# Up sums of a gated MLP copied out of PSUM by ScalarE, with a shorter ring of second weights

## The edit

ScalarE gets a new piece, `empty_up`, at the fifth place of each MLP block: it copies the up sum with its bias from PSUM to one of two new buffers `up`. TensorE waits for this copy (`emptied`) and no longer for VectorE's multiply. VectorE multiplies two SBUF tiles. The ring of second weights has two buffers, and each is filled one block later; the tile of zeros for clearing the routing tables is half as wide, and repeated twice as often in the same transfers.

```diff
--- before.py
+++ after.py
@@ -23,7 +23,7 @@
 
 PAIRS = [(c, g) for g in range(KD) for c in range((g * SW) // P, ((g + 1) * SW - 1) // P + 1)]
 NV = len(PAIRS) * P
-STAGES = 3
+STAGES, STAGES2 = 3, 2
 ROOMS = 3
 BEGIN = 22
 CLEARS = 8
@@ -170,6 +170,11 @@
     return sum(2 if kind == MLP else 1 for kind, _ in ORDER[:n])
 
 
+def ups_before(n):
+
+    return sum(1 for kind, _ in ORDER[:n] if kind == MLP)
+
+
 def weights_due(n):
 
     return [q for q in range(len(EXPERTS))
@@ -217,6 +222,7 @@
         z_high, q_high, exped, turned_high, att_high, sims_copied = (
             sem("z_high"), sem("q_high"), sem("exped"), sem("turned_high"), sem("att_high"), sem("sims_copied"))
         retrieval_exp, gated, hidden_high = sem("retrieval_exp"), sem("gated"), sem("hidden_high")
+        emptied = sem("emptied")
         first_high, second_high, plane_high, kv_high = (
             sem("first_high"), sem("second_high"), sem("plane_high"), sem("kv_high"))
         row_added, probs_scaled, rooted = sem("row_added"), sem("probs_scaled"), sem("rooted")
@@ -230,7 +236,7 @@
         zeroed, scattered = ([sem(f"{n}{i}") for i in range(2)] for n in ("zeroed", "scattered"))
         weights_in = [sem(f"weights_in{i}") for i in range(ROOMS)]
         stage1_in = [sem(f"stage1_in{i}") for i in range(STAGES)]
-        stage2_in = [sem(f"stage2_in{i}") for i in range(STAGES)]
+        stage2_in = [sem(f"stage2_in{i}") for i in range(STAGES2)]
         x0_in, bias_in = [sem(f"x0_in{t}") for t in range(TT)], sem("bias_in")
         x_in, out_out = [sem(f"x_in{i}") for i in range(3)], [sem(f"out_out{i}") for i in range(3)]
 
@@ -242,7 +248,7 @@
         token = sb("token", [P, TT])
         dump = sb("dump", [P, HT])
         earlier = sb("earlier", [P, HT, HT], bf16)
-        zero = sb("zero", [P, ST])
+        zero = sb("zero", [P, ST // 2])
         xt = [sb(f"xt{i}", [P, TT, D]) for i in range(3)]
         bq_c = [bias_col[:, k:k + 1] for k in range(KD)]
         bk_c = [bias_col[:, KD + k:KD + k + 1] for k in range(KD)]
@@ -288,10 +294,10 @@
         z_plain, z_room = [z_plain0, z_plain1], [z_room0, z_room1]
         zTs = [tuple(z[:, o:o + KD * ST].rearrange("p (k t) -> p k t", k=KD) for o in (0, KD * ST)) for z in z_room]
         stage1 = [sb(f"stage1_{i}", [P, 2 * D]) for i in range(STAGES)]
-        stage2 = [sb(f"stage2_{i}", [P, D]) for i in range(STAGES)]
+        stage2 = [sb(f"stage2_{i}", [P, D]) for i in range(STAGES2)]
         first = [(sb(f"first{i}H", [P, 2 * D], f32r), sb(f"first{i}L", [P, 2 * D], f32r)) for i in range(2)]
         second = [(sb(f"second{i}H", [P, D], f32r), sb(f"second{i}L", [P, D], f32r)) for i in range(2)]
-        gate = [sb(f"gate{i}", [P, ST]) for i in range(2)]
+        gate, up = ([sb(f"{w}{i}", [P, ST]) for i in range(2)] for w in ("gate", "up"))
         hid = [(sb(f"hid{i}H", [P, ST], f32r), sb(f"hid{i}L", [P, ST], f32r)) for i in range(2)]
         dense = [sb(f"dense{i}", [P, ST]) for i in range(ROOMS)]
         place = [sb(f"place{i}", [P, TT, HT], u32) for i in range(2)]
@@ -395,8 +401,8 @@
 
             def clear(i, c):
                 rows = slice(c * NEXP * ST // CLEARS, (c + 1) * NEXP * ST // CLEARS)
-                sp.dma_start(table[i][rows, :].rearrange("(p r n) o -> p r (n o)", p=P, n=ST),
-                             zero[:, :].unsqueeze(1).to_broadcast([P, NEXP // CLEARS // P, ST])
+                sp.dma_start(table[i][rows, :].rearrange("(p r n) o -> p r (n o)", p=P, n=ST // 2),
+                             zero[:, :].unsqueeze(1).to_broadcast([P, 2 * NEXP // CLEARS // P, ST // 2])
                              ).then_inc(zeroed[i % 2], 16)
 
             def prepare(b_):
@@ -419,10 +425,10 @@
             def fill2(n):
                 if n < BLOCKS:
                     kind, j = ORDER[n]
-                    if n >= STAGES:
-                        sp.wait_ge(second_low, n - STAGES + 1)
+                    if n >= STAGES2:
+                        sp.wait_ge(second_low, n - STAGES2 + 1)
                     src = mlp[j][:, 2 * D:3 * D] if kind == MLP else exp[j][:, D:2 * D]
-                    sp.dma_start(stage2[n % STAGES][:, :], src).then_inc(stage2_in[n % STAGES], 16)
+                    sp.dma_start(stage2[n % STAGES2][:, :], src).then_inc(stage2_in[n % STAGES2], 16)
 
             def fill_weights(q):
                 i, eb = q // EB, q % EB
@@ -512,7 +518,6 @@
             sp.wait_ge(vals_low, 1)
             for n in range(STAGES):
                 fill1(n)
-            fill2(0)
             retrieve(0, 0, 0)
             for c in range(CLEARS):
                 clear(1, c)
@@ -522,7 +527,7 @@
                 for place_, (part_, half, todo) in enumerate(STEPS[n]):
                     if place_ == 0:
                         fill1(n + STAGES)
-                        fill2(n + 1)
+                        fill2(n)
                         for q_ in weights_due(n):
                             fill_weights(q_)
                         if FB - 1 <= n % NB < FB - 1 + CLEARS and i + 2 < NST:
@@ -684,7 +689,7 @@
                 if m < 0:
                     return
                 if ORDER[m][0] == MLP and sums_before(m) + 1 == s - 2:
-                    pe.wait_ge(hidden, m + 1)
+                    pe.wait_ge(emptied, ups_before(m) + 1)
                 else:
                     pe.wait_ge(gated, m + 1)
 
@@ -982,16 +987,14 @@
             def split_second(n):
                 hi, lo = second[n % 2]
                 v.wait_ge(second_high, n + 1)
-                v.tensor_tensor(lo[:, :], stage2[n % STAGES][:, :], f(hi[:, :]), ALU.subtract).then_inc(second_low, 1)
+                v.tensor_tensor(lo[:, :], stage2[n % STAGES2][:, :], f(hi[:, :]), ALU.subtract).then_inc(second_low, 1)
 
             def hide(n):
                 m, (kind, j) = n % 2, ORDER[n]
                 v.wait_ge(gated, n + 1)
                 if kind == MLP:
-                    s = sums_before(n) + 1
-                    v.wait_ge(summed, s + 1)
-                    v.scalar_tensor_tensor(gate[m][:, :], bank[4 + s % 2][:, :], bu_c[j], gate[m][:, :],
-                                           ALU.add, ALU.mult).then_inc(hidden, 1)
+                    v.wait_ge(emptied, ups_before(n) + 1)
+                    v.tensor_tensor(gate[m][:, :], up[m][:, :], gate[m][:, :], ALU.mult).then_inc(hidden, 1)
                 else:
                     q_ = EXPERTS.index(n)
                     v.wait_ge(weights_in[q_ % ROOMS], 16 * (q_ // ROOMS + 1))
@@ -1156,10 +1159,10 @@
                     a.activation(first[n % 2][0][:, 0:o], stage1[n % STAGES][:, 0:o], ACT.Copy).then_inc(first_high, 1)
 
             def split_second(n):
-                a.wait_ge(stage2_in[n % STAGES], 16 * (n // STAGES + 1))
+                a.wait_ge(stage2_in[n % STAGES2], 16 * (n // STAGES2 + 1))
                 if n > 1:
                     a.wait_ge(projected, n - 1)
-                a.activation(second[n % 2][0][:, :], stage2[n % STAGES][:, :], ACT.Copy).then_inc(second_high, 1)
+                a.activation(second[n % 2][0][:, :], stage2[n % STAGES2][:, :], ACT.Copy).then_inc(second_high, 1)
 
             def silu(n):
                 m, (kind, j) = n % 2, ORDER[n]
@@ -1171,6 +1174,15 @@
                     a.activation(gate[m][:, :], bank[4 + s % 2][:, :], ACT.Silu, bias=bg_c[j]).then_inc(gated, 1)
                 else:
                     a.activation(gate[m][:, :], bank[4 + s % 2][:, :], ACT.Silu).then_inc(gated, 1)
+
+            def empty_up(n):
+                m, (kind, j) = n % 2, ORDER[n]
+                if kind == MLP:
+                    s = sums_before(n) + 1
+                    a.wait_ge(summed, s + 1)
+                    if n > 1:
+                        a.wait_ge(hidden, n - 1)
+                    a.activation(up[m][:, :], bank[4 + s % 2][:, :], ACT.Identity, bias=bu_c[j]).then_inc(emptied, 1)
 
             def split_hidden(n):
                 a.wait_ge(hidden, n + 1)
@@ -1228,6 +1240,8 @@
                         split_second(n - 1)
                     elif place_ == 2:
                         silu(n)
+                    elif place_ == 4:
+                        empty_up(n)
                     beside(todo)
             split_hidden(BLOCKS - 1)
             split_second(BLOCKS - 1)
```

## The computation

```python
x = x + xattn(layernorm(x), ctx)          # 16 heads of 32, softmax over 77 keys
h = layernorm(x)
# retrieval: top 8 of 64 keys twice, top 8 of the 64 pairs, per head (4 heads)
w = silu(einsum('btd,bthkd->bthk', h, down_embed[idx])) * softmax(scores)
experts = einsum('bthk,bthkd->btd', w, up_embed[idx])
mlp = silu(h @ Wg + bg) * (h @ Wu + bu) @ Wd + bd
x = x + mlp + experts
```

## The kernel as it stood

| | |
|---|---|
| time, median of 3 | 2429.3 us (2425.2 to 2429.77) |
| profiled execution | 2430.48 us, span 2429.2 us |
| mean granted clock of TensorE | 0.988 |
| PE busy | 2305.3 us (95%) |
| DVE busy | 1726.3 us (71%) |
| ACT busy | 1089.7 us (45%) |
| POOL busy | 1216.4 us (50%) |

### Its profile

How to read it: one execution, slowest core, us unless ns; L and a number is a source line. 1 busy time by engine, 2 the same in 40 slices (tenths; PEclk the granted TensorE clock), 3 DMA queues, 4 the chain that set the end, 5 groups by cost and what they waited for, 6 DMA issues and landing times.

```text
span 2429.2 us, 30345 instructions
## 1 busy us (share of the span) xinstructions
PE 2305.3 (95%) x10216; PEld 1853.0 (76%) x10216; DVE 1726.3 (71%) x3790; ACT 1089.7 (45%) x1635; POOL 1216.4 (50%) x1105
## 2 busy tenths in 40 slices
PE   7789999998999999998999999999999999999999
PEld 5567778777887778777887778877788777877877
DVE  5697757975699656977579676796659966597334
ACT  3334544454444534455344454444534554354333
POOL 2057831776147731776217762277514774157620
PEclk8999999999999999999999999999999999999999
DMA  3644445643476434885258663696437963279833
GB/s 127 223 109 79 68 136 182 102 91 57 156 181 107 86 70 152 168 152 74 76 193 139 94 84 93 190 128 94 79 122 195 118 78 72 83 128 122 100 115 105
DMA packets 160361, 287.09 MB, mean 118 GB/s; under 512 B 49230, under 2 KB 49230, under 8 KB 156750
## 3 DMA queue, kind: packets, MB, share of 16 engines
q1 hardware_dynamic: 127438, 284.56, 55.3%
q0 software_dynamic: 32768, 0.59, 1.1%
HBM read 239.71 MB, written 45.00 MB: 117 GB/s over the span
## 4 chain that ended last, share of the span: by engine, by line
PE 47%; DVE 20%; POOL 19%; issue 10%; ACT 3%; DMA 1%; ACTq 0%; DVEq 0%; POOLq 0%
POOL routing L1268 19%; PE bank L375 15%; PE bank L377 15%; PE bank L376 15%; PE bank L372 2%; DVE first0L L979 1%; DVE first1L L979 1%; DVE den L842 1%; DVE mx L831 1%; DVE gate L998 1%; DVE seen L951 1%; DVE second1L L985 1%; DVE share L947 1%; DVE second0L L985 1%; DVE same L937 1%
## 5 line engine op out<-in xcount | busy, mean ns | idle before, releaser
L1268 POOL DMA_INDIRECT routing<-share,place x1024 | 1115.7, 1090 | 742.6 <-issue 366.8
L375 PE MATMUL bank<-zT,first0H 128*128 128x512 f32 x768 | 309.2, 403 | 28.9 <-DVE first0L L979 15.6
L375 PE MATMUL bank<-zT,first1H 128*128 128x512 f32 x768 | 310.1, 404 | 19.3 <-DVE gate L993 10.6
L377 PE MATMUL bank<-zT,first1L 128*128 128x512 f32 x768 | 303.8, 396 | 0.0
L376 PE MATMUL bank<-zT,first1H 128*128 128x512 f32 x768 | 303.7, 395 | 0.0
L376 PE MATMUL bank<-zT,first0H 128*128 128x512 f32 x768 | 303.7, 395 | 0.0
L377 PE MATMUL bank<-zT,first0L 128*128 128x512 f32 x768 | 303.6, 395 | 0.0
L1179 ACT ACTIVATE hid0H<-gate 128x512 fp32r<-128x512 f32 x128 | 80.8, 631 | 408.6 <-PE bank L377 208.7
L1179 ACT ACTIVATE hid1H<-gate 128x512 fp32r<-128x512 f32 x128 | 80.9, 632 | 346.2 <-PE bank L377 175.9
L1260 POOL TENSOR_TENSOR xt<-xt,bd_row 128x512 f32<-128x512 f32 x32 | 49.4, 1544 | 362.9 <-DVE zn L776 346.1
L375 PE MATMUL bank<-second0H,hid0H 128*128 128x512 f32 x512 | 202.1, 395 | 1.0 <-DVE xt L1009 1.0
(11 more groups left out here) (160 smaller groups left out, 4846.1 us busy)
## 6 DMA issues: line engine op xcount, KB each, us to landing
stage<-in_mlp SPq DMA_DIRECT2D x128, 512.0 KB, 8.1
stage<-in_experts SPq DMA_DIRECT2D x256, 256.0 KB, 3.3
routing<-zero SPq DMA_DIRECT2D x64, 512.0 KB, 4.8
stage<-in_mlp SPq DMA_DIRECT2D x128, 256.0 KB, 8.4
dense<-routing SPq DMA_DIRECT2D x128, 256.0 KB, 3.8
routing<-share,place POOLq DMA_INDIRECT x1024
xt<-in_x SPq DMA_DIRECT2D x32, 256.0 KB, 6.4
plane<-in_wqT SPq DMA_DIRECT2D x8, 1024.0 KB, 7.3
```

Of the source, the lines that this page charges most:

```text
L375: pe.matmul(o, lH, rH, start=start, stop=False)
L377: return pe.matmul(o, lL, rH, start=False, stop=stop)
L1268: g_.indirect_dma_start(out=table[i], out_offset=bass.IndirectOffsetOnAxis(ap=place[i % 2][:, t, k:k + 1], axis=0), in_=share[i % 2][:, t, ...
```

## Measured

Change in run time: +0.66%.

The changed kernel is slower, not faster. Timed first, it took 2441.2 us (2437.06 to 2450.84, 5 runs) against 2427.44 us before: a ratio of 1.0066 with a 95% interval of 1.005 to 1.0083. Both say slower; why the second distance is larger stays open.

What follows compares the result with a forecast made beforehand. TensorE was taken to set the time, busy 2305 of 2429 us, so only its stalls could shrink. The sum 2429 - 23.6 + 8 + 1 + 1 gave about 2415 us, range 2404 to 2427.

Steps and rivals of the forecast that it cites:

- the price of the ring: Second weights' ring: each block loads one block later, landing 3.3 to 8.4 us against over a block's slack; 0 to 2 us.
- The gain: TensorE's waits for VectorE's multiply, which frees the up sum's PSUM bank, go away: 23.6 us in 17 waits.
- gave 8 us back: TensorE, arriving earlier in softmax stretches, waits there instead for VectorE's next first weights and softmax pieces: 8 us.
- The other side named in the prediction: ScalarE, held in order, frees the bank no sooner; VectorE waits more, second weights come late: 2436 us, slower at 0.08.

Runs made afterwards that it cites:

- the second distance: The whole change, unedited, timed again later beside the kernel before: 2465.41 us against 2432.41, ratio 1.0127.
- its control: Kernel before, with ring of three and full-width zeros, parts of second weights made later: 2473.8 us, ratio 1.0168.

## Looking back

### Why the prediction was wrong

The prediction was 2415 us, 12 to 14 us less than before; the kernel took 2441.2 us at first and 2465.41 us when timed again.

**The main cause is the shorter ring of second weights.** With this ring alone, no copy by ScalarE, the kernel took 2461.2 us against 2434.07 (1.0119), and 1.0123 with the narrower zeros as well; the whole change, timed in the same manner, came to 1.0127. With the copy alone and the ring of three it took 2433.9 us against 2434.07 (1.0008, interval 0.9989 to 1.0028). Within the noise the ring's cost is the whole of the change's.

**The step that failed is the price of the ring, put at 0 to 2 us, where 27 to 29 us were measured with the ring alone** (in the first timing the whole change cost 13.8 us). It was priced from median landing times, 3.3 us for expert weights and 8.4 us for MLP weights, against "more than a block of slack". Medians of the whole span hid the few landings that bind. The slow landings were there in the kernel before: the fills of second weights took 2.4 to 19.6 us to land (median 6.1), and 2.6 to 18.7 us (median 6.4) with the ring alone. What changed is the time in hand. In expert blocks the time from a fill's issue to ScalarE's use of it fell from a median of 14.8 us to 8.9 us, since a block there lasts under 6 us, and the shortest, up to where ScalarE was ready for the weights, from 7.1 to 3.1 us (SyncE's issues against ScalarE's instructions, block by block). At the end of one tile, where the DMA share is 1.02, the fill of the same block took 11.8 us in the kernel before and was issued 13.7 us ahead of its use; in the changed kernel it held ScalarE until 13.3 us after its issue, and had been issued 9.1 us ahead. The late ones add up: 133.7 us of ScalarE's waits in the whole change timed again, 95.1 us with the ring alone, 5.1 us with the copy alone, 6.8 us before. Most stand in the last five of a tile's 32 blocks (41.6 of 56.0 us in the first timing's profile, 68.7 of 133.7 us in the later one).

**How a late fill reaches TensorE.** ScalarE and VectorE run in order. At 1601 us ScalarE stood 4.24 us for the fill, VectorE 3.2 us for ScalarE's high part and 1.2 us for the gate's activation, and TensorE then 5.4 us for VectorE's products, first weights mostly. That route is read from the trace. Over the whole span another stands out: with the short ring and narrower zeros TensorE's waits grew by 23.0 us (118.5 to 141.5), and 19.1 us of these are waits for the gate's activation, which ScalarE does behind the high part of the second weights. It is not the only road. With the second weights' parts made behind the activation TensorE no longer waited for it at all, and the ring still cost 24 us beside its control; there VectorE stood 142.6 us for the high part, against 107.2 us in the control. But this order alone made the kernel 43 us slower, so what each road carries in the changed kernel stays open. What fills the DMA engines was settled only in part: moving the token loads of 256 KB to other blocks took the ratio from 1.0123 to 1.0078, with overlapping intervals, and left 118.2 of 127.1 us of the waits.

**The gain was overrated as well.** The prediction took 23.6 us of TensorE's waits for the multiply away and gave 8 us back. The waits did go, and TensorE never stood for the copy. But with the copy alone the waits for first weights rose from 23.8 to 44.0 us, TensorE's waits in all came to 123.6 us against 118.5, and the time did not move. VectorE makes the low parts of the first weights too; that a bank freed early only lets TensorE meet the same busy engine at its next product fits these waits, but was not tested by itself. VectorE's multiply now also waits for the copy: VectorE stood 103.6 us for it in the changed kernel, 52.8 us for the sum before.

**The slower clock is a small part.** Behind some stalls the granted clock drops to the 1.2 GHz level; over 1610 to 1620 us it was 0.66 in the mean. For the span it was 0.988 before and 0.984 after. The prediction did not count it. TensorE's busy time for the same 10216 matmuls grew by 4.2 us (2305.3 to 2309.5), and its waits by 6.7 us, in a profiled span that grew by 10.7 us. With the short ring and narrower zeros the clock was 0.988 as before, and that profiled span was still 25.2 us longer, 23.0 us of it waits.

**Two rivals.** A multiply of two SBUF tiles can be held up by GpSimd's additions, once by 3.4 us (shown in the last section). But with these additions cut short in both kernels, the changed one was slower by 29 us, 2451.45 against 2422.39, not by less. The other side named in the prediction, 2436 us, had ScalarE's strict order free the bank no sooner, with late second weights as an addition. The addition is what came true; the main part did not, since TensorE never stood for the copy, and its time was too low.

### What to carry to other kernels

Price a shorter ring by the longest landings in the stretch where the DMA engines are full, against the shortest time from issue to use, not by medians of the span. Both can be read in the trace of the kernel before, the second less one block. Before you take a wait on a busy engine off TensorE's path, look at what that engine owes TensorE next: if its queue is the cause, the wait may only move there (here 23.6 us went and 20.2 us came). Split a change that pays for one thing with another (here buffers for the copy, taken from a ring) and time the payment alone.

### What the runs showed of the hardware

The multiply of two SBUF tiles was stretched where GpSimd added rows. The timelines of VectorE and of GpSimd in the changed kernel (start us, duration us; the three additions are merged in one line):

```profile
1167.56 4.13 DVE L997 TENSOR_TENSOR gate<-up,gate 128x512 f32<-128x512 f32 x1 [2.82 <-ACT up L1185]
```

```profile
1167.40 3.74 POOL L1274 TENSOR_TENSOR xt<-xt,bo_row 128x512 f32<-128x512 f32 x3
```

The multiply began 0.16 us after the first of three additions and ended 0.55 us after the last, 4.13 us instead of 0.69. In the kernel before, the multiply that reads the sum from PSUM ran in 0.75 us beside the same additions:

```profile
1169.97 0.75 DVE L993 SCALAR_TENSOR_TENSOR gate<-bank,bias_col,gate 128x512 f32<-128x512 f32 x1 [2.10 <-PE bank L377]
```

```profile
1169.28 3.77 POOL L1260 TENSOR_TENSOR xt<-xt,bo_row 128x512 f32<-128x512 f32 x3
```

None of the 128 multiplies before was longer than 0.753 us. The Trainium skill, "SBUF — State Buffer", section "Who interferes with whom", says that a VectorE instruction with two SBUF inputs contends with a GpSimd instruction that reads SBUF, and that one with at most one, outside VectorE's 2-port modes, does not. By that rule the move of the sum from PSUM to SBUF brings the multiply into this conflict; the trace agrees, 4.13 us against 0.75 us. With the additions cut to 8 columns no such stretch was left, the longest multiply taking 0.754 us. Behind the stretched multiply TensorE stood 3.1 us for VectorE's next instruction; before, no wait for that one was longer than 1.8 us:

```profile
PE bank L378 <- DVE narrow L860: 3.1, 1, 3.1
```
